# Head-mixture phase: two row tiles per go, small uses dealt anew, two buffers for turned heads

### What does this kernel compute?

```python
def _L0_ffn_ref(x, Wq, Wk, Ws, Wd, Wv, Wo):      # 8 heads of 64, 5 experts, SEL = 2
    q = (x @ Wq).reshape(b, t, h, dh).transpose(0, 2, 1, 3)
    k = (x @ Wk).reshape(b, t, h, dh).transpose(0, 2, 1, 3)
    gl_v = (x @ Ws).reshape(b, t, h, e)
    wv = _topk_mask(gl_v, SEL) * jax.nn.sigmoid(gl_v)
    xv = jnp.einsum('btd,edk->btek', x, Wv)
    v = jnp.einsum('bthe,btek->bhtk', wv, xv)
    scores = jnp.einsum('bhid,bhjd->bhij', q * scale, k)
    probs = jax.nn.softmax(scores, axis=-1)
    attn = jnp.einsum('bhij,bhjd->bihd', probs, v)
    gl_o = (x @ Wd).reshape(b, t, h, e)
    mask_o = _topk_mask(gl_o, SEL)
    return jnp.einsum('bthe,bthk,ekd->btd', mask_o, attn, Wo)
```

### Which lines change?

TensorE, ScalarE and VectorE now take two row tiles in one go. TensorE's order in a go is: scores of both tiles, a place for a small use, attention products of both, a place, the two transposes of the first tile, a place, the two of the second, a place. ScalarE computes the exponentials of both tiles first and then moves both tiles' transposes, with the same four places spread in between; VectorE takes both maxima at the start of a go. The small uses and VectorE's pieces have other places among the 32. The tile that takes the turned heads (attT) has two buffers, and ScalarE waits, before it writes one, for the transposes that read it before.

```diff
@@
-    USES = {0: "back2", 2: "xnT", 3: "v0", 4: "v1", 5: "v2", 6: "v3", 8: "q0", 9: "k0", 10: "back3", 12: "q1",
-            13: "k1", 14: "y0", 15: "y1", 16: "y2", 17: "out", 18: "back0", 20: "q2", 21: "k2", 26: "back1",
-            28: "q3", 29: "k3"}
-    PIECES = {0: ["prodA2"], 1: ["prodB2"], 2: ["first_sum2"], 3: ["second_sum2"], 4: ["take_v0"],
-              7: ["beats", "count1", "count2"], 8: ["take_v1", "count3", "count4"], 9: ["pick"],
-              10: ["prodA3"], 11: ["prodB3"], 12: ["first_sum3"], 13: ["second_sum3"], 14: ["stats"],
-              16: ["weights0"], 18: ["add_out", "prodA0"], 19: ["prodB0"], 20: ["second_sum0"],
-              24: ["weights1"], 26: ["prodA1"], 27: ["prodB1"], 28: ["first_sum1"], 29: ["second_sum1"],
-              30: ["weights2", "weights3", "xn"]}
+    USES = {0: "back2", 3: "xnT", 4: "v0", 5: "v1", 6: "v2", 7: "v3", 8: "q0", 10: "k0", 12: "back3", 15: "q1",
+            16: "k1", 17: "q2", 18: "k2", 19: "y0", 20: "y1", 21: "y2", 22: "out", 24: "back0", 27: "q3",
+            28: "back1", 31: "k3"}
+    PIECES = {0: ["prodA2"], 1: ["prodB2"], 2: ["first_sum2"], 4: ["take_v0"], 5: ["second_sum2"], 6: ["stats"],
+              8: ["take_v1", "beats", "count1", "count2", "count3", "count4"], 9: ["pick"],
+              12: ["prodA3"], 13: ["prodB3"], 15: ["first_sum3"], 16: ["second_sum3"],
+              17: ["weights0"], 20: ["xn", "weights1"], 22: ["add_out"], 24: ["prodA0"], 25: ["prodB0"],
+              26: ["second_sum0", "weights2"], 28: ["prodA1"], 29: ["prodB1"], 30: ["first_sum1"],
+              31: ["second_sum1", "weights3"]}
...
@@
...
         prob, probT = sb("prob", [P, 2, 2, T, S]), sb("probT", [P, 2, T, S])
-        attT = sb("attT", [P, S])
+        attT = sb("attT", [P, 2, S])
...
@@
                 act.wait_ge(in_turned, g * STEPS + 2 * i + hh + 1)
                 nc.scalar.activation(probT[:, hh, i, :], PS[:, TURN + hh, :], ACT.Copy).then_inc(turned_taken, 1)
 
-            def pair_att(g):
+            def pair_att(g, pr, turned):
+
                 act.wait_ge(in_att, g + 1)
-                nc.scalar.activation(attT[:, :], PS[:, ATT, :], ACT.Copy).then_inc(attT_ready, 1)
+                if turned is not None:
+                    act.wait_ge(in_misc, turned)
+                nc.scalar.activation(attT[:, pr % 2, :], PS[:, ATT, :], ACT.Copy).then_inc(attT_ready, 1)
 
             def run_use(name, b, n):
                 if name == "xnT":
@@
 
             act.wait_ge(consts_ready, 1 + E)
 
+            def read_by(b, p, kind):
+
+                name = (None, "back2", "back3", "back0")[p]
+                if name is None:
+                    return misc_base(kind, b)
+                return None if skipped(name, kind) else number(name, kind, b) + 1
+
             def batch(b, kind):
                 for p in range(PAIRS):
                     g = b * PAIRS + p
                     nb, np_ = (b, p + 1) if p + 1 < PAIRS else (b + 1, 0)
-                    for a in range(STEPS):
-                        i, hh = a // 2, a % 2
-                        if a == STEPS - 1 and not (kind == "first" and p == 0):
-                            pair_att(g - 1)
-                        take_turned(g, i, hh)
-                        name, n = use_at(p * STEPS + a, kind, b)
+                    ahead = p + 1 < PAIRS or kind != "last"
+                    place["pair"] = np_
+
+                    def move(i):
+                        for hh in range(2):
+                            if i == T - 1 and hh == 1 and not (kind == "first" and p == 0):
+                                pair_att(g - 1, (p - 1) % PAIRS, read_by(b, p, kind))
+                            take_turned(g, i, hh)
+
+                    def exp_ahead(i):
+                        if ahead:
+                            for hh in range(2):
+                                exp(nb * PAIRS + np_, i, hh, not (kind == "first" and p == 0))
+
+                    def small(at):
+                        name, n = use_at(p * STEPS + at, kind, b)
                         if name:
                             run_use(name, batch_of(name, b), n)
-                        if p + 1 < PAIRS or kind != "last":
-                            place["pair"] = np_
-                            exp(nb * PAIRS + np_, i, hh, not (kind == "first" and p == 0))
+
+                    for i in range(0, T, 2):
+                        exp_ahead(i)
+                        small(2 * i)
+                        exp_ahead(i + 1)
+                        small(2 * i + 1)
+                        move(i)
+                        small(2 * i + 2)
+                        move(i + 1)
+                        small(2 * i + 3)
 
...
@@
                 batch(b, "middle")
             batch(B - 2, "late")
             batch(B - 1, "last")
-            pair_att(B * PAIRS - 1)
+            pair_att(B * PAIRS - 1, PAIRS - 1, misc_base("last", B - 1) + count("last"))
             for n, name in enumerate(EPILOGUE):
                 run_use(name, B - 1, misc_base("last", B - 1) + count("last") + n)
 
@@
                 elif name[:4] == "back":
                     pe.wait_ge(attT_ready, b * PAIRS + int(name[4]) + 1)
                     for i in range(T):
-                        last = nc.tensor.transpose(misc[:, i * P:(i + 1) * P], attT[:, i * P:(i + 1) * P], ident[:, :])
+                        last = nc.tensor.transpose(misc[:, i * P:(i + 1) * P], attT[:, int(name[4]) % 2, i * P:(i + 1) * P], ident[:, :])
                 elif name[0] == "y":
                     c = int(name[1])
                     if c == 0:
@@
                         nb, np_, k_taken = b, p + 1, misc_base(kind, b)
                     else:
                         nb, np_, k_taken = b + 1, 0, 0 if kind == "last" else number("k0", kind, b) + 1
-                    for i in range(T):
-                        if p + 1 < PAIRS or kind != "last":
-                            scores(nb * PAIRS + np_, np_, i, k_taken, True)
-                        if p:
-                            attend(b, g - 1, p - 1, i, not (kind == "first" and p == 1))
-                        elif kind != "first":
-                            attend(b - 1, g - 1, PAIRS - 1, i, True)
-                        for hh in range(2):
-                            turn(g, p, i, hh, started)
-                            name, n = use_at(p * STEPS + 2 * i + hh, kind, b)
+                    for i0 in range(0, T, 2):
+                        def small(a):
+                            name, n = use_at(p * STEPS + 2 * i0 + a, kind, b)
                             if name:
                                 run_use(name, batch_of(name, b), n)
+
+                        for i in (i0, i0 + 1):
+                            if p + 1 < PAIRS or kind != "last":
+                                scores(nb * PAIRS + np_, np_, i, k_taken, True)
+                        small(0)
+                        for i in (i0, i0 + 1):
+                            if p:
+                                attend(b, g - 1, p - 1, i, not (kind == "first" and p == 1))
+                            elif kind != "first":
+                                attend(b - 1, g - 1, PAIRS - 1, i, True)
+                        small(1)
+                        for i in (i0, i0 + 1):
+                            for hh in range(2):
+                                turn(g, p, i, hh, started)
+                            small(2 + i - i0)
 
             pe.wait_ge(w_loaded, 16 * N_LOADS)
             for n, name in enumerate(PROLOGUE):
@@
                 for at in range(PAIRS * STEPS):
                     p, a = at // STEPS, at % STEPS
                     nb, np_ = (b, p + 1) if p + 1 < PAIRS else (b + 1, 0)
-                    if a % 2 == 0 and (p + 1 < PAIRS or kind != "last"):
+                    if a % 4 == 0 and (p + 1 < PAIRS or kind != "last"):
                         pair_max(nb * PAIRS + np_, np_, a // 2)
+                        pair_max(nb * PAIRS + np_, np_, a // 2 + 1)
                     if kind == "first" and at in (1, 3):
                         first_values(own, DVE_TILES[at // 2])
                     for name in PIECES.get(at, []):
```

### What did one profiled run look like?

How to read it: one execution, slowest core, us unless ns; L and a number is a source line. 1 busy time by engine, 2 the same in 40 slices (tenths; PEclk the granted TensorE clock), 3 DMA queues, 4 the chain that set the end, 5 groups by cost and what they waited for, 6 DMA issues and landing times. The chain is left out here.

```text
span 2377.9 us, 50374 instructions
## 1 busy us (share of the span) xinstructions
PE 2064.5 (87%) x16753; PEld 1053.0 (44%) x16753; DVE 1774.1 (75%) x3156; ACT 1482.6 (62%) x3200; POOL 1160.3 (49%) x1246
## 2 busy tenths in 40 slices
PE   6999978999999999999999999836888888888866
PEld 3666643444444444444444444423444444444343
DVE  6788755887887878878788787647888887888444
ACT  5777635666676666766667666602776776777631
POOL 5454414576545775547755477032454454554400
PEclk9999987999999999999999999956999999999977
DMA  2000000000000000000000000002212121212065
GB/s 80 2 2 2 2 16 0 1 1 0 0 0 0 0 0 0 0 0 0 0 0 0 0 0 1 1 17 59 66 49 62 46 63 47 63 52 57 4 226 173
DMA packets 69610, 65.03 MB, mean 27 GB/s; under 512 B 9153, under 2 KB 59938, under 8 KB 69410
## 3 DMA queue, kind: packets, MB, share of 16 engines
q1 hardware_dynamic: 69410, 62.49, 8.9%
HBM read 44.90 MB, written 17.56 MB: 26 GB/s over the span
## 5 line engine op out<-in xcount | busy, mean ns | idle before, releaser
L775 ACT ACTIVATE b_probT<-banks 128x512 f32<-128x512 f32 x512 | 305.9, 598 | 324.4 <-PE banks L864 324.1
L728 POOL TENSOR_TENSOR b_vprod<-b_xvg,b_wv 128x2560 f32<-128x2560 f32 x62 | 277.8, 4480 | 454.4 <-DVE b_wv L983 451.9
L1672 DVE TENSOR_REDUCE c_nmax<-banks 128x2 f32<-128x1024 f32 (+3 forms) x512 | 402.9, 817 | 105.8 <-PE banks L1549 100.6
L954 DVE TENSOR_REDUCE b_nmax<-banks 128x2 f32<-128x1024 f32 x256 | 312.4, 1221 | 192.6 <-PE banks L854 187.4
L764 ACT ACTIVATE b_prob<-banks,b_nmax 128x512 f32<-128x512 f32 x512 | 352.2, 688 | 19.6 <-DVE b_nmax L954 18.1
L1386 POOL TENSOR_SCALAR_AFFINE_SELECT c_ex<-c_ex 128x256 f32<-128x256 f32 x512 | 201.9, 406 | 318.6 <-ACT c_ex L1462 213.6
L864 PEld LDWEIGHTS banks<-ident,b_prob 128*128 128x128 f32 x2048 | 229.5, 141 | 262.7 <-issue 186.5
L1462 ACT ACTIVATE c_ex<-banks 128x512 f32<-128x512 f32 x512 | 277.6, 595 | 95.4 <-PE banks L1564 92.3
L864 PE MATMUL banks<-ident,b_prob 128*128 128x128 f32 x2048 | 313.3, 280 | 6.7 <-ACT b_probT L775 0.4
L875 PE MATMUL banks<-b_probT,b_v 128*64 128x512 f32 x1024 | 277.1, 620 | 30.4 <-issue 21.7
L854 PE MATMUL banks<-b_k,b_q 64*128 64x512 f32 x1024 | 293.7, 651 | 3.2 <-ACT b_prob L764 2.4
(11 more groups left out here) (256 smaller groups left out, 3586.8 us busy)
## 6 DMA issues: line engine op xcount, KB each, us to landing
d_w<-in_L_ffn_w SPq DMA_DIRECT2D x16, 1024.0 KB, 15.0
c_stack<-c_parts SPq DMA_DIRECT2D x192, 64.0 KB, 2.0
c_k<-c_stack SPq DMA_DIRECT2D x128, 96.0 KB
c_q<-c_stack SPq DMA_DIRECT2D x64, 96.0 KB
x<-in_L_attn_x SPq DMA_DIRECT2D x16, 256.0 KB, 2.9
out<-x SPq DMA_DIRECT2D x16, 256.0 KB, 3.7
d_b<-in_L_ffn_w SPq DMA_DIRECT2D x8, 256.0 KB
c_q<-c_shifts SPq DMA_DIRECT2D x64, 12.0 KB
```

What stands on the lines that cost most here:

```text
L728: own.only(nc.gpsimd.tensor_tensor(vprod[:, :, :, :], xvg[:, i, 0:VC].rearrange("p (a e k) -> p a e k", a=1, e=E).to_broadcast([P, H, E, DH]),
L775: nc.scalar.activation(probT[:, hh, i, :], PS[:, TURN + hh, :], ACT.Copy).then_inc(turned_taken, 1)
L954: nc.vector.tensor_reduce(nmax[:, pr % 2, i, :], PS[:, 2 * (i % 2):2 * (i % 2) + 2, :], AX.X, ALU.max, negate=True).then_inc(max_ready, 1)
L1672: last = nc.vector.tensor_reduce(nmax[:, hf, t, hh:hh + 2], PS[:, buf:buf + 2, c0:c0 + (t + 1) * P], AX.X, ALU.max, negate=True)
```

### How fast was the old version?

| what | value |
|---|---|
| time, median of 3 runs (lowest to highest) | 2376.83 us (2370.56 to 2379.89) |
| the profiled execution: its time, and its span | 2379.57 us, 2377.9 us |
| busy in the span: PE, DVE, ACT, POOL | 87%, 75%, 62%, 49% |
| score matmuls (L854), second phase: count, mean of one | 1024, 651 ns |
| transposes of probabilities (L864): count, mean of one | 2048, 280 ns |
| attention matmuls (L875): count, mean of one | 1024, 620 ns |
| moves out of banks 4 and 5 (ACT L775): count, mean of one | 512, 598 ns |

### Did it help?

Run time went up by 2.7%.

The changed kernel took 2440.9 us (median of 5 runs, 2434.16 to 2444.96), the kernel before 2376.63 us beside it: 1.0274 times as long, 95% interval 1.0257 to 1.029. The prediction of 2346 us, and its range up to 2384 us, were wrong, and so was the direction. The profiled execution of the changed kernel has a span of 2443.2 us.

What follows compares the result with a forecast made beforehand. The prediction took TensorE to bound the second phase. Removed waits of 50 us less 19 us charged for a late VectorE gave 31 us off, so 2346 us, 8 times in 10 between 2312 and 2384; slower had 0.19.

Steps and rivals of the forecast that it cites:

- The change takes no work from any engine, so only that idle time can come back.: Second phase: engines' work stays the same; only TensorE's idle time, 44 us of 640 or 81 in the phase, is recoverable.
- The waits to be removed, 50 us in the phase: TensorE's waits for ScalarE to empty bank 7 (11.2 us) and move out of bank 6 (9.8 + 6.1): 27 us of 640.
- The loop just fits.: Inside each go: maximum, four exponentials and moves take about 5.7 us; TensorE reaches the second tile's transposes after some 6 us.
- The charge for a late VectorE, 1.2 us a batch: Two full goes need about 10.6 us of VectorE where a go lasts 9.2, delaying the next; 19 us in all.
- The strongest way to the other side: VectorE, 79% busy, late in most goes; lags over 1 us stop TensorE at transposes in five of eight: about 2400 us.

### Why was the prediction wrong?

**The main cause** is VectorE's work beside GpSimd's. With GpSimd's values cut to an eighth the changed kernel took 2321.7 us and the kernel before 2367.3, so the new order was 45.5 us faster; with all of GpSimd's work it was 64.3 us slower. The difference, 110 us, is what GpSimd's work costs the new order over the old. The largest piece found is the normalising of the next batch's rows, moved from the end of the batch, where GpSimd was done, to a place in the middle of GpSimd's work: put back alone it gave 34 us (2406.5 us), and moved alone, in the kernel before, it cost 187 us (2562.8 us), a wait included for the factor (rstd) that GpSimd computes for it. The rest, some 75 us, is not split by the runs: with one more piece put back, a set of weights, the time stayed (2405.4 us), and another operation met GpSimd's in its place.

**"The change takes no work from any engine, so only that idle time can come back."** This step failed twice. An engine's work got longer by being moved: the normalising took 2136 ns an operation where it took 345. And TensorE's own work got shorter: like products stand together now, and the first product behind a switch of kinds takes longer (693 ns for a score matmul there, 589 for those that follow). Timeline of the kernel before, one tile at full clock:

```profile
929.31 1.13 PE L854 MATMUL banks<-b_k,b_q 64*128 64x512 f32 x4
...
930.37 1.08 PE L875 MATMUL banks<-b_probT,b_v 128*64 128x512 f32 x4
...
931.38 0.66 PE L864 MATMUL banks<-ident,b_prob 128*128 128x128 f32 x4
```

and of the changed kernel, two tiles:

```profile
947.34 1.99 PE L881 MATMUL banks<-b_k,b_q 64*128 64x512 f32 x8
...
949.25 1.12 PE L921 MATMUL banks<-b_xnT,b_wq 128*128 128x512 f32 x2
...
950.31 1.94 PE L902 MATMUL banks<-b_probT,b_v 128*64 128x512 f32 x8
...
952.18 1.09 PE L891 MATMUL banks<-ident,b_prob 128*128 128x128 f32 x8
```

From start to start, scores and attention products of two tiles take 2 x (1.06 + 1.01) = 4.14 us in the old order and 1.91 + 1.87 = 3.78 in the new, 0.36 us a go and 2.9 us a batch. With the cut in GpSimd's work the two orders leave TensorE about as idle (4.6 and 4.7 us a batch), and nearly all of the new one's gain of 3.5 us a batch (69.8 us where the old one takes 73.3) is in this busy time, not in the waits.

**The waits to be removed, 50 us in the phase:** TensorE's waits before a k projection that stands straight behind its q, and before a pair's first attention product. Right as far as it went: both are gone. But even with GpSimd's work cut, 33.9 us of waits for moves and 7.3 for a k projection at the batch's end stand in 640 us in their place.

**"The loop just fits."** In a go the second tile's transposes need the first tile's moved out, behind four exponentials and a maximum; the prediction had 5.7 us for this chain and some 6 us until TensorE needs it. Nearly right: with GpSimd's work cut, where the maxima began as soon as they could, the transposes came 5.8 us after the scores' start and TensorE had waited 0.3 to 0.4 us, twice a batch. Longer waits, up to 1.9 us, came only where the maxima began late, once a batch behind the counts and the pick, and once behind a set of weights.

**The charge for a late VectorE, 1.2 us a batch.** This is the term that was mis-sized and turned the sign. It counted VectorE's operations in two full goes at the lengths that they had in the kernel before (its 4.2 us for two sums is 4.0 by their means there). Measured, TensorE's waits for the sum into x and for moves were (50.5 + 28.7) us of 640, or 9.6 us in a batch of 77.7; with GpSimd's work cut the waits for moves were 3.7 us a batch, and those for the sum were gone. And TensorE's mean granted clock in the 640 us went from 1.00 to 0.94, for which the prediction's sum had no term.

**The strongest way to the other side** that the prediction named was VectorE late in most goes and TensorE stopped at the transposes, at about 2400 us. The engine was right. The reason given, two maxima at once, was not the main one: with GpSimd's work cut the maxima still came in twos and the new order was the faster one, and TensorE's largest wait was for the sum into x, not at the transposes.

The profile before held the sign. A sum of two SBUF operands had a mean of 2205 ns where a product of the same size from PSUM took 1485, and a weights operation of 40 columns had a mean of 793 ns and a shortest of 199. With GpSimd's work cut in that kernel the two took 1490 and 202 ns: what they had met was GpSimd. TensorE hardly waited for VectorE then, 3.0 us of 640 for the sum into x.

What stays open is why the old order bears such meetings and the new one does not. ScalarE waited 0.3 us of 640 for maxima in the old order and 188.3 in the new, but with GpSimd's work cut it still waited 144.9, so this wait alone does not say. With the normalising put back and the moves put ahead of the exponentials in ScalarE's list TensorE waited at the scores instead, and the kernel took 2440.6 us.

### What carries over to other kernels?

Before a piece of VectorE's work is moved, look at what GpSimd does at its new place: a short operation on SBUF, such as the normalising or the weights here, can last as long as the GpSimd operation beside it, and all that stands behind it in VectorE's list is as late. When pieces are put back one by one and the time stops moving, look for the next piece that meets the same operation; taking the disputed work away in both kernels, as here GpSimd's, settles in two runs what moving pieces does not. Grouping like matmuls shortened TensorE's busy time by itself here, so the sum of a reordering needs that term too.

### What did the runs show of the hardware?

Some of VectorE's operations on SBUF did not run beside GpSimd's but took turns with them: four normalising operations took 1.12 us alone and 8.40 us beside one GpSimd operation of 4.48 us and three of about 1.27, each ending within 0.1 us of one of them; a weights operation of 0.20 us lasted up to 4.26. Not all did: with the normalising put back, a reciprocal of one SBUF operand took 0.20 us in the midst of a GpSimd product of 5.61 us, and the weights right behind it took 4.04. Operations that read PSUM did not slow: the maximum stayed at 1218 to 1222 ns in all kernels measured, and the product at 1479 to 1492. The Trainium skill, on the page "SBUF — State Buffer", section "Who interferes with whom", says that VectorE and GpSimd share one pair of ports, that a VectorE operation with two SBUF inputs contends with a GpSimd operation that reads SBUF, as does one in a mode that uses both ports, and that the one that is second waits for the whole of the other's instruction. The trace agrees for the weights (two SBUF tensors, up to 4.26 us). The normalising (one SBUF tensor, 4.50 us) behaved the same way; no run here shows in which mode it ran.

GpSimd's operations got longer as well: its long product took 5.61 us where a sum of VectorE's had begun 0.89 us ahead of it, and 4.48 at its shortest.

In the changed kernel TensorE's granted clock was 1.00 up to 912.6 us, fell while TensorE stood still (4.35 us in all, until 913.7), and was 0.50 until 918.3 us; from 921 us it was 1.00 again. The Trainium skill, on the page "TensorE: Matmul & The Clock Gate", section "What's actually happening", names these two levels, 1.2 and 2.4 GHz, and says that the engine's recent activity picks between them. So a stall of TensorE costs more than its own length: the eight attention matmuls behind that one took 1.74 us longer than usual.
